# All four blocks of a pair normalised by VectorE in layers 0 to 2 of a graph block

**Profile.** The page is one execution under the profiler, slowest core; times in us unless marked ns, Lnnn a source line. Parts: engine busy times, 40 slices in busy tenths (PEclk is TensorE's granted clock), DMA queues, the critical chain, the costliest instruction groups (busy, mean ns, idle before and its releaser), DMA issues.

```text
span 114.2 us, 1470 instructions; the slowest of 8 cores (107.8 to 114.2 us)
## 1 busy us (share of the span) xinstructions
PE 86.9 (76%) x486; PEld 71.8 (63%) x486; DVE 76.7 (67%) x223; ACT 49.0 (43%) x108; POOL 54.3 (48%) x70
## 2 busy tenths in 40 slices
PE   4752914997948795959699949799999999999100
PEld 4621813784634384546379949698999999899000
DVE  5160058017788999998936999929590199788991
ACT  4010120233543694936699850659830332422400
POOL 2000696531699999396899938520800002002221
PEclk9999996569999999999999999999999999999975
DMA  1688989996000000000000000000000000100103
GB/s 55 176 150 221 201 238 327 311 345 234 24 3 6 0 0 0 3 3 0 0 0 6 0 0 0 0 0 0 6 0 0 0 0 3 52 0 0 46 0 92
DMA packets 6382, 7.14 MB, mean 62 GB/s; under 512 B 483, under 2 KB 5731, under 8 KB 6246
## 3 DMA queue, kind: packets, MB, share of 16 engines
q1 hardware_dynamic: 6374, 7.04, 21.7%
HBM read 6.51 MB, written 0.52 MB: 62 GB/s over the span
## 4 chain that ended last, share of the span: by engine, by line
DVE 33%; PE 30%; DMA 10%; issue 9%; SPq 6%; POOL 6%; ACT 2%; POOLq 1%; DVEq 0%
DMA adj<-in_adj 10%; PE bank L1203 10%; PE bank L1246 8%; DVE shift L733 4%; DVE bn L720 3%; POOL rstd L370 3%; PE bank L1047 3%; SPq L249 2%; DVE stats L724 2%; DVE var_eps L727 2%; PE bank L1033 2%; PE bank L1151 2%; PE bank L1179 2%; DVE room L802 2%; DVE room L785 1%
## 5 line engine op out<-in xcount | busy, mean ns | idle before, releaser
L1203 PE MATMUL bank<-conv_h,w_hi 128*128 128x256 f32 x52 | 15.1, 290 | 1.4 <-DVE conv_l L818 1.4
L376 POOL TENSOR_TENSOR rstd<-var_eps,minus_half 128x2 f32<-128x2 f32 (+1 forms) x5 | 3.2, 641 | 26.1 <-DVE var_eps L928 26.1
L1203 PE MATMUL bank<-conv_l,w_hi 128*128 128x256 f32 x52 | 14.7, 283 | 0.0
L1203 PE MATMUL bank<-conv_h,w_lo 128*128 128x256 f32 x52 | 14.7, 283 | 0.0
L370 POOL TENSOR_TENSOR rstd<-var_eps,minus_half 128x2 f32<-128x2 f32 x12 | 8.8, 734 | 11.4 <-DVE var_eps L727 11.2
L1047 PE MATMUL bank<-adjt,x_in 128*128 128x256 f32 x16 | 7.9, 664 | 8.3 <-DMA x_in<-in_x 4.9
L333 POOL TENSOR_TENSOR w_lo<-w_raw,w_hi 128x384 fp32r<-128x384 f32 (+1 forms) x13 | 12.2, 959 | 1.2 <-ACT w_hi L583 1.2
L1047 PEld LDWEIGHTS bank<-adjt,x_in 128*128 128x128 f32 x16 | 4.9, 327 | 10.4 <-DMA x_in<-in_x 5.4
L1203 PEld LDWEIGHTS bank<-conv_h,w_hi 128*128 128x128 f32 x52 | 9.8, 189 | 1.7 <-DVE conv_l L818 1.6
L1203 PEld LDWEIGHTS bank<-conv_h,w_lo 128*128 128x128 f32 x52 | 9.9, 189 | 0.0
L1203 PEld LDWEIGHTS bank<-conv_l,w_hi 128*128 128x128 f32 x52 | 9.8, 189 | 0.0
(11 more groups left out here) (147 smaller groups left out, 255.4 us busy)
## 6 DMA issues: line engine op xcount, KB each, us to landing
w_raw<-in_w_split SPq DMA_DIRECT2D x1, 1280.0 KB, 12.9
adjt<-in_adj_t SPq DMA_DIRECT2D x4, 256.0 KB, 7.8
adj<-in_adj SPq DMA_DIRECT2D x2, 512.0 KB, 12.0
adjt_kept<-in_adj_t SPq DMA_DIRECT2D x2, 512.0 KB, 12.5
w_raw<-in_w_split SPq DMA_DIRECT2D x1, 576.0 KB, 12.9
x_in<-in_x SPq DMA_DIRECT2D x2, 256.0 KB, 7.7
mask_in<-in_mask SPq DMA_DIRECT2D x2, 256.0 KB, 7.9
out_x<-room SPq DMA_DIRECT2D x3, 128.0 KB, 1.8
```

Source lines behind the costliest of these rows:

```text
L1203: op = pe.matmul(out.rearrange("p (g n) -> p g n", g=2), block_of(wp, w), part[which][:, :, k:k + half], start=(at == 0 and n == 0), stop= ...
```

**Starting point.**

| what | value |
|---|---|
| time, median of 2 runs | 116.29 us (116.02 to 116.56) |
| the profiled execution, its own time | 115.98 us |
| its span on the slowest core | 114.2 us (cores: 107.8 to 114.2) |
| TensorE matmul busy | 86.9 us, 76% of the span |
| VectorE busy | 76.7 us, 67% |
| ScalarE busy | 49.0 us, 43% |
| GpSimd busy | 54.3 us, 48% |
| the chain that ended last | VectorE 33%, TensorE 30%, DMA 10%, issue 9%, GpSimd 6%, ScalarE 2% |

**Reference program.**

```python
# x (32, 256, 128), adj (32, 256, 256), nodemask (32, 256)
def _layernorm(x, axis=-1, eps=1e-05):
    m = jnp.mean(x, axis=axis, keepdims=True)
    v = jnp.var(x, axis=axis, keepdims=True)
    return (x - m) / jnp.sqrt(v + eps)

x = _layernorm(x + _L0_gnn_ref(x, adj, ...))        # adj @ (x @ W) + bias, leaky
x = _layernorm(x + _L1_gnn_ref(x, adj, ...))        # ((1 + eps) x + adj @ x), two dense layers
x = _layernorm(x + _L2_gnn_ref(x, nodemask, adj, ...))  # softmax(mask(adj * (x W x^T))) @ x
x = _layernorm(x + _L3_gnn_ref(x, adj, ...))        # 17-tap convolution, messages, gates
```

**Change tried.**

`shift` and ScalarE's `norm0`, `norm1`, `norm2` go. VectorE's `normalize` takes a graph `g` and is called twice for each layer and pair; the call for graph 1 stands where `shift` stood.

```diff
-            def scaled(n, p, dst, z, name):
-                act.wait_ge(sem(f"shift{n}"), p.n)
-                for i in range(tiles, blocks):
-                    act.activation(dst[:, i, :], block_of(z, i), ACT.Identity, bias=p.shift[:, n, i:i + 1],
-                                   scale=p.rstd[:, n, i:i + 1]).then_inc(sem(name), 1)
...
-            def shift(n, p):
-                dve.wait_ge(sem(f"rstd{n}"), 2 * p.n)
-                dve.scalar_tensor_tensor(out=p.shift[:, n, tiles:blocks], in0=p.stats[:, n, tiles:blocks, 0], scalar=-1.0,
-                                         in1=p.rstd[:, n, tiles:blocks], op0=ALU.mult, op1=ALU.mult)\
-                    .then_inc(sem(f"shift{n}"), 1)
...
-            def normalize(n, p, dst, z, name):
-                dve.wait_ge(sem(f"rstd{n}"), 2 * p.k + 1)
-                for i in range(tiles):
+            def normalize(n, p, g, dst, z, name):
+                dve.wait_ge(sem(f"rstd{n}"), 2 * p.k + g + 1)
+                for i in range(tiles * g, tiles * (g + 1)):
                     dve.tensor_scalar(dst[:, i, :], block_of(z, i), p.stats[:, n, i, 0:1], p.rstd[:, n, i:i + 1],
-                                      ALU.subtract, ALU.mult).then_inc(sem(name), 1)
+                                      ALU.subtract, ALU.mult).then_inc(sem(f"{name}_g{g}"), 1)
...
-            norm0(a)
-            shift0(a)
+            norm0(a, 0)
+            norm0(a, 1)
             residual0(b)
             statistics0(b, 0)
-            norm0(b)
+            norm0(b, 0)
             statistics0(b, 1)
-            shift0(b)
+            norm0(b, 1)
...
-            norm1(a)
-            shift1(a)
+            norm1(a, 0)
+            norm1(a, 1)
             bias_in_parts(GATE_BIAS, SUMMED_ROWS, False)
...
-            norm1(b)
+            norm1(b, 0)
             invert_sums(a)
-            shift1(b)
+            norm1(b, 1)
             residual2(a)
             statistics2(a, 0)
             statistics2(a, 1)
-            norm2(a)
-            shift2(a)
+            norm2(a, 0)
+            norm2(a, 1)
             weigh_scores(b, 0)
...
-            norm2(b)
+            norm2(b, 0)
             base_xc(a)
-            shift2(b)
+            norm2(b, 1)
             low_features(a)
```

More of the change, by code:

```diff
@@ L156, in __init__ @@
                 self.rstd = own("rstd", [P, 4, blocks])
-                self.shift = own("shift", [P, 4, blocks])
                 self.u0, self.relu0, self.z0 = slot(0), slot(1), slot(2)
@@ L757, in statistics0, with norm0 @@
                 statistics(0, p, g, p.z0)
[L759 to L763, removed]
+            def norm0(p, g):
+                normalize(0, p, g, p.x1, p.z0, "x1")
             def residual1(p):
@@ L771, in statistics1, with norm1 @@
                 statistics(1, p, g, p.z1)
[L773 to L777, removed]
+            def norm1(p, g):
+                normalize(1, p, g, p.x2, p.z1, "x2")
             def weigh_scores(p, g):
@@ L808, in statistics2, with norm2 @@
                 statistics(2, p, g, p.z2)
[L810 to L814, removed]
+            def norm2(p, g):
+                normalize(2, p, g, p.x3, p.z2, "x3")
             def low(name, part, src, high, p, ready):
```

**Estimate beforehand.** The prediction took VectorE to bound the kernel's middle. It summed 4.7 us of added waits and about -1.5 us for fewer collisions to a forecast of +3.1, 119.4 us, between 116.0 and 121.8.

**Outcome.** Slower: a run takes 5.2% more time than it did.

The changed kernel takes 122.25 us, median of 11 runs; the kernel before, 10 runs beside it, takes 116.16 us. The ratio is 1.0525, 95% interval 1.0469 to 1.058: some 6.1 us slower.

The account below looks back on a forecast made before the run.

Parts of the forecast that it names:

- VectorE bounds the middle, TensorE the end: From 28 to 55 us the chain of waits stays on VectorE, only later on TensorE; VectorE's change moves the rest.
- The 1.21 us of the removed two-number instruction (the shift) was a wait: At the shift's place: VectorE's instruction ends only with GpSimd's long operation; the first added normalisation pays the same.
- a second normalisation pays a second one: Where the shift stood: the second added normalisation also pays GpSimd's next operation, 4.7 us in all on VectorE.
- the five places: Layer 0 of b +1.25, layer 1 of a +1.40, of b +1.27, layer 2 of a +0.3, of b +0.5 us.
- The fifth: Layer 2 of pair b: the added normalisations estimated to cost +0.5 us.
- The strongest way to the other side: VectorE pays some 0.3 us per place, x tiles ready 0.6 us earlier: 113.9 us; faster by over 2%: 0.14.
- The 1.5 us taken off: Conversions behind the shifted place should meet fewer GpSimd operations: about -1.5 us, estimated from 1.2 us per meeting.
- ScalarE's 0.88 us saved: ScalarE's work behind the shift goes; x tiles about 0.6 us earlier (0.88 less 0.3) in layers 1 and 2.

**Why the change costs 6 us, and where the prediction missed.**

The main cause is that the two normalisations added for each layer and pair of graphs stand on VectorE exactly where GpSimd begins its next whole-tile operations, and wait for them. At the first three of five places each waits for one; in layer 2 pair a's normalisations meet one long operation and pair b's two. The pairs took 2.49, 2.61, 2.63, 1.27 and 2.23 us, where a pair takes 0.60 us uncontested. When GpSimd waited until the pair was done, with nothing else changed, the time fell from 1.0525 to 1.0058 times that of the kernel before.

The Trainium skill, "SBUF — State Buffer", section "Who interferes with whom", states that VectorE in a two-port mode, `tensor_scalar` among the operations that can enter one, and GpSimd exclude each other on a shared port pair for a whole instruction. The trace agrees for the tile-wide operations, 2.49 us for two normalisations beside 2.48 us of GpSimd; it does not for the rstd operation, where a pair took 0.60 us beside 0.76 us of GpSimd.

**VectorE bounds the middle, TensorE the end: right, but for one stretch.** Between 60 and 66 us the changed kernel waits for TensorE, which the step on TensorE's clock below takes up. The delay reached by 80 us arrives at the end: the distances of pair a start 6.2 us later and the span is 6.1 us longer.

**The 1.21 us of the removed two-number instruction (the shift) was a wait, and a second normalisation pays a second one: right, with one place too small.** Released from GpSimd, the shift of the kernel before took 0.16 us. The forecast for the five places was +1.25, +1.40, +1.27, +0.3 and +0.5 us, 4.7 in all. The trace has VectorE's list moving on later by 1.28, 1.39, 1.42, 0.32 and 1.53 us, 5.9 in all. The fifth was an estimate without a row of its own: two GpSimd operations of 0.99 us stand there.

**The strongest way to the other side, that the second normalisation slips in before GpSimd's next operation: refuted.** It did so at none of the four places where two long operations follow each other; the remaining one, layer 2 of pair a, has a single long operation.

**The 1.5 us taken off because conversions behind the shifted place would meet fewer GpSimd operations: wrong. This is the step that failed.** It took one end of a collision and forgot that the same delay moves other instructions into one. At the conversions themselves the sign was wrong. The six instructions that split the gate biases took 6.91 us in place of 5.81: one conversion fell from 1.38 to 0.86, but another rose from 0.59 to 1.38 and a subtraction from 0.97 to 1.64. Elsewhere there were gains, 0.75 us in three small steps and 0.79 us where the first feature product behind the fifth place fell from 1.47 to 0.68 us. All collisions that moved add up to some -0.4 us with this last one and to +0.35 without it, in place of the -1.5.

That collisions move and do not vanish was seen again when GpSimd was held back in the kernel before. Six shifts fell from 5.4 to about 1 us, and only 1.2% of the time, 1.4 us, came back. In its trace a two-column addition in the statistics took 1.16 us in place of 0.17 to 0.49, a bias subtraction 1.64 in place of 0.97 and a later conversion 1.36 in place of 0.29.

**TensorE's clock: not in the prediction at all.** TensorE was busy for only 1.44 of the 3 us before 61 us, waiting for x3, layer 2's output. In the window from 60 to 66 us its granted clock was 0.71 to 0.72, a mean between the levels of 1.2 and 2.4 GHz, where the kernel before had 1.00. From the first high part of x3 to the first convolved rows it took 5.27 us in place of 3.54. With idle matrix products in the gaps the clock stayed at 1.00 and it took 4.21, 1.06 us less. The changed kernel itself has one core of eight that kept 1.00 there, and it took 4.21 us too, against 5.27 to 5.50 on the seven others. So 1.06 us of this stretch are the clock. The whole time fell with the filled gaps to 1.040 times that of the kernel before, an interval (1.032 to 1.0481) that just overlaps the changed kernel's (1.0469 to 1.058): likely the same 1 us, not certain. The Trainium skill, "TensorE: Matmul & The Clock Gate", Part 1, calls the halved clock the default that activity releases; the filled kernel agrees.

**ScalarE's 0.88 us saved: it arrived and was spent.** The high part of x3 started 3.9 us later than before, while VectorE's list stood 4.8 us later, so x3 gained 0.9 us. The lower clock then cost 1.06 us, and x3's low part, which VectorE takes up only behind b's scores, another 0.67 us: together 0.8 us more than was gained.

The parts, on the slowest core of each trace, up to TensorE's distances: 5.9 us at the contested places, -0.4 for the collisions that moved, +0.8 from b's scores to the first convolved rows, and -0.1 because the trace of the changed kernel began the stretch earlier. That is 6.2 us. The forecast was 4.7 - 1.5 = 3.2 us (written as +3.1), with nothing for the clock. The 3 us that it lacked are 1.1 of the sum taken off, 1.2 at the contested places and 0.8 in the stretch with the lower clock.

Of the whole, some 2.0 us are not what holding GpSimd back removes: with GpSimd held back in both kernels the changed one is still 1.8% slower (0.7 to 2.8%). By estimate, five pairs of 0.60 us in place of five shifts of 0.16 us are 2.2 us.

**What to carry to other kernels.**

An instruction on two numbers per partition that takes 1.2 us is not working but waiting; before replacing it by larger ones, look at what the other engine starts at that moment, and price each new instruction with the operation it will meet. Where two engines exclude each other, a shift of one list moves the collisions about: count those that arise as well as those that go, or reckon with zero. Holding the other engine back behind a critical instruction is a cheap test, here worth 4.7% in one kernel and 1.2% in the other.

**What the runs showed of the hardware.**

- GpSimd's rstd operation (a power on two columns, 0.76 us) did not delay VectorE's normalisations beside it, 0.60 us a pair; its tile-wide additions and products did, to 2.49 us.
- At the one place where they met, GpSimd's comparison of an integer mask, 1.50 us, did not hold up the last of four half-size normalisations: the four ended 0.6 us after it began.
- VectorE's normalisation of 64 columns is hardly cheaper than one of 128: four took 0.98 us, 0.25 each, where two of 128 took 0.60, 0.30 each.
- The same work of TensorE and ScalarE, from the first high part of x3 to the first convolved rows, took 4.21 us at a granted clock of 1.00 and 5.27 to 5.50 us at 0.62 to 0.71, on cores of one execution.
- Fourteen float32 products of 128x128 by 128 columns were 28 instructions and 3.29 us at full clock.
